# Six of 16 scan states in the turned layout, and the states dealt anew over the steps

### Which function is being tuned?

```python
xs = jnp.stack([x1, x2, x1[:, :, ::-1], x2[:, :, ::-1]], axis=1)
x_dbl = jnp.einsum('bkdl,kcd->bkcl', xs, x_proj_w)
dts, Bsx, Csx = jnp.split(x_dbl, [R, R + N], axis=2)      # N = 16 states
delta = jax.nn.softplus(jnp.einsum('bkrl,kdr->bkdl', dts, dt_w) + dt_b[None, :, :, None])
A = -jnp.exp(A_logs).reshape(K, DI, N)                    # K = 4 directions, DI = 128
out_y = selective_scan(xs, delta, A, Bsx, Csx, Ds.reshape(K, DI))
# per position l and state n:  h = exp(delta*A[n]) * h + delta*u*B[n,l];  y = sum_n h*C[n,l] + D*u
```

### What does the change do?

Turned states go from 5 to 6, GpSimd's stay 3, VectorE's go from 8 to 7. The steps at which each kind stands are new. The preparation of the next group moves by one step: V, L, soft and sum one later, T one earlier. `KEEP_AT`, `AHEAD`, `LEAD` and `LAG` stay. The B columns of the turned states are now copied in two strided copies, since the six are not evenly spaced.

```diff
-    ON_TURN = (2, 5, 8, 11, 14)
+    ON_TURN = (1, 3, 6, 8, 11, 13)
     TURNED = len(ON_TURN)
...
-                        dve.tensor_copy(b_cols[:, q, :, :, :],
-                                        rows[:, :, :, ON_TURN[0]:ON_TURN[-1] + 1:ON_TURN[1] - ON_TURN[0]])\
-                           .then_inc(st["cols"], 1)
+                        for half in range(2):
+                            last = dve.tensor_copy(b_cols[:, q, :, :, half::2],
+                                                   rows[:, :, :, ON_TURN[half]:ON_TURN[half + 4] + 1:5])
+                        last.then_inc(st["cols"], 1)
...
-            ON_POOL = (1, 7, 12)
+            ON_POOL = (5, 10, 15)
             ON_DVE = N - len(ON_POOL) - TURNED
             FETCH = 6
-            V_AT = 1.5
-            L_AT = 4.5
-            T_AT = 13.5
+            V_AT = 2.5
+            L_AT = 5.5
+            T_AT = 12.5
             LEAD = 4
-            SOFT_AT = 1
-            SUM_AT = 4
+            SOFT_AT = 2
+            SUM_AT = 5
             KEEP_AT = 4
             AHEAD = 6
             LAG = 4
```

### Where does the old version spend its time?

How to read it: one execution, slowest core, us unless ns; L and a number is a source line. 1 busy time by engine, 2 the same in 40 slices (tenths; PEclk the granted TensorE clock), 3 DMA queues, 4 the chain that set the end, 5 groups by cost and what they waited for, 6 DMA issues and landing times. The chain is left out here.

```text
span 11821.2 us, 127103 instructions
## 1 busy us (share of the span) xinstructions
PE 9697.8 (82%) x40424; PEld 4940.6 (42%) x40424; DVE 8726.5 (74%) x6806; ACT 6307.3 (53%) x12188; POOL 7101.7 (60%) x3732
## 2 busy tenths in 40 slices
PE   7887887788787788788778878777798988979997
PEld 3443443343343344344334334322333333329997
DVE  6996996898899699699699789855585766661112
ACT  4775774776676477577377577655343433330000
POOL 3994993897797399499289689700273645540000
PEclk8998998899999899899899999888898989889998
DMA  3664663564565366466366466500232232320001
GB/s 122 216 212 141 216 212 111 205 212 168 189 214 192 124 213 214 144 216 214 103 209 215 154 204 216 185 15 28 74 95 86 80 100 81 99 94 3 2 2 58
DMA packets 519464, 1665.85 MB, mean 141 GB/s; under 512 B 72976, under 2 KB 110832, under 8 KB 517368
## 3 DMA queue, kind: packets, MB, share of 16 engines
q1 hardware_dynamic: 463448, 1505.83, 37.6%
q0 software_dynamic: 55296, 151.07, 4.3%
HBM read 1542.11 MB, written 114.31 MB: 140 GB/s over the span
## 5 line engine op out<-in xcount | busy, mean ns | idle before, releaser
L1025 POOL TENSOR_TENSOR s_prod<-s_hs,s_cs 128x1024 f32<-128x1024 f32 x2048 | 4777.2, 2368 | 224.1 <-PE p_banks L829 139.4
L829 PE MATMUL p_banks<-s_prod,s_ident 128*128 128x512 f32 x8192 | 3878.5, 611 | 6.4 <-POOL s_prod L1025 6.0
L1712 POOL DMA_INDIRECT s_corners<-corner_table,s_index x1152 | 1176.9, 1022 | 1723.8 <-issue 1200.4
L829 PEld LDWEIGHTS p_banks<-s_prod,s_ident 128*128 128x128 f32 x8192 | 1551.4, 198 | 1538.4 <-issue 1432.6
L884 ACT ACTIVATE p_banks<-s_work,s_a_neg 128x1024 f32<-128x1024 f32 x1408 | 1563.5, 1110 | 905.3 <-DVE s_hs L999 893.9
L999 DVE TENSOR_TENSOR_SCAN s_hs<-p_banks,s_carry,s_dbu 128x1024 f32<-128x1024 f32 x768 | 1781.9, 2339 | 0.0
L906 ACT ACTIVATE s_gate<-s_gate,s_b_cols 128x128 f32<-128x128 f32 x5120 | 1616.2, 386 | 0.3
L1017 POOL TENSOR_TENSOR s_dbu_pool<-s_dbu_pool,s_work 128x1024 f32<-128x1024 f32 x384 | 907.7, 2364 | 764.3 <-DVE s_work L976 764.3
L960 DVE TENSOR_TENSOR s_dbu<-s_work,p_banks 128x1024 f32<-128x1024 f32 x1024 | 1228.4, 1200 | 47.1 <-PE p_banks L771 46.4
L999 DVE TENSOR_TENSOR_SCAN s_hs<-s_gate,s_carry,p_banks 128x1024 f32<-128x1024 f32 x480 | 1125.6, 2345 | 34.8 <-issue 31.4
L771 PE MATMUL p_banks<-s_split,s_select 96*128 96x512 bf16 x2048 | 650.3, 400 | 560.0 <-DVE s_work L950 479.9
(11 more groups left out here) (256 smaller groups left out, 12279.5 us busy)
## 6 DMA issues: line engine op xcount, KB each, us to landing
s_cs<-bc_rows SPq DMA_DIRECT2D x2048, 512.0 KB, 4.4
s_dbu_pool<-bc_rows SPq DMA_DIRECT2D x384, 512.0 KB
s_split<-bc_parts SPq DMA_DIRECT2D x384, 64.0 KB, 3.5
s_x<-x_after_layer SPq DMA_DIRECT2D x48, 512.0 KB, 5.9
s_corners<-corner_table,s_index POOLq DMA_INDIRECT x1152
corner_table<-s_corners SPq DMA_DIRECT2D x8, 2178.0 KB
s_u<-x SPq DMA_DIRECT2D x32, 512.0 KB, 5.9
gate_kept<-s_gate SPq DMA_DIRECT2D x32, 512.0 KB, 2.6
```

The lines of the kernel that those rows point to most:

```text
L829: last = pe.matmul(y_ps[:, j, :], ident[:, :], prod[:, s % PROD_BUFS, half_of(j)], start=(n == 0), stop=(n == N - 1))
L1025: pool.tensor_tensor(prod[:, s % PROD_BUFS, :], hs[:, s % STATES, :], cs[:, s % C_BUFS, :], ALU.mult)\
L1712: pool.indirect_dma_start(out=corners[:, t % CORNER_BUFS, k, :], out_offset=None, in_=table[:, :], in_offset=bass.IndirectOffsetOnAxis(ap= ...
```

### What were the times without the change?

| | before |
|---|---|
| time, median of 3 | 11828.84 us (11821.43 to 11835.87) |
| the profiled execution's own time | 11822.86 us |
| its span in the profile | 11821.2 us |
| busy, share of the span: TensorE | 9697.8 us, 82% |
| VectorE | 8726.5 us, 74% |
| ScalarE | 6307.3 us, 53% |
| GpSimd | 7101.7 us, 60% |

### What was predicted before the run?

The prediction took a loop through VectorE, GpSimd and TensorE as the bound: 33.8 us to step 14's buffer, six scans (13.6), three products (3.5) make 50.9 a group, 3.1 more; 120 groups, about 370 us; forecast 12180 us, range 12030 to 12280.

### Faster or slower?

New time over old: 1.0387, so slower.

The changed kernel takes 12287.74 us (median; 12285.62 to 12290.28), the kernel before 11831.74 us in the same rounds: 456 us more, a ratio of 1.0387 with a 95% interval of 1.0375 to 1.0400.

What follows compares the result with a forecast made beforehand.

Steps and rivals of the forecast that it cites:

- The loop through VectorE, GpSimd and TensorE: Scan stage: late scans wait for GpSimd's products, GpSimd's product of step 4 for TensorE's addition of step 0; group 50.9 us.
- GpSimd's product of step 4 starts about 9.8 us after `keep_y`, plus 0.7: Scan-stage group: start of this product, 7.5 us after keep_y starts before the change, moves to about 9.8, plus 0.7 estimated.
- The reason given, that `soft_sum` moves behind the scan of step 4: VectorE's order: soft_sum comes one scan (2.26 us) later, delaying the spread ahead of step 0's addition on TensorE.
- 0.7 us because the logarithm comes late: ScalarE: copy, softplus and turned halves crowd there, so an estimated 0.7 us was added for the logarithm.
- Step 14's buffer is the one that holds VectorE: Scan stage: ten GpSimd operations of 2.33 us stand ahead of step 14's buffer, reaching 33.8 us.
- 3.1 us a group in 120 groups, 370 us: Scan stage: each group takes 50.9 us, 3.1 more than 47.8; 120 groups give about 370 us.
- The other side, near 11675 us if GpSimd keeps ahead: Scan stage: groups fall to GpSimd's own 20 operations of 2.33 us, 46.6 us; time near 11675 us; chance of faster 0.10.

### Why was the prediction wrong in its size and in the reason it gave, and right in the loop?

The main cause of the measured 456 us is a wait inside TensorE's program order. In each group the addition of step 0 stands behind a spread (step 7) and a turn (step 6) that both wait for the scan of step 4; GpSimd's product of step 4 waits for that addition, 4.80 us in place of 1.12, and GpSimd has no slack to give: its 20 operations of 2.32 us and this wait are the group. The number that shows it: with the addition alone moved ahead of both, and all else as in the change, the kernel took 11720.18 us, 568 less than the changed kernel and 0.96% less than the kernel before.

Point by point:

- *The loop through VectorE, GpSimd and TensorE sets the group, not VectorE's work.* Right. VectorE lost a product of 1.2 us in each group, and the group grew by 3.39 us, averaged over all 128.
- *GpSimd's product of step 4 starts about 9.8 us after `keep_y`, plus 0.7.* Right in size: 10.23 in the group shown, 10.07 on average.
- *The reason given, that `soft_sum` moves behind the scan of step 4.* This step failed. With the preparation put back to the steps of before, so that `soft_sum` again followed `keep_y` at once, the kernel took 12290.36 us, no less. The turn of step 6 stands ahead of the addition, and it waits for the scan of step 4 on its own account, since it writes the banks which that scan reads. (Before the change step 5's turn stood there, which needs only the scan of step 3.) So the turn began just 0.72 us sooner after `keep_y`, and the lower clock took that back: 5.28 us from the turn's start to the product, against 4.70. The prediction named the turn as standing in the way but gave it no wait, and had no term for the clock. Only with that turn behind the addition did the preparation count: 11884.08 us with the old, 12153.77 with the new.
- *0.7 us because the logarithm comes late.* Did not happen: `soft_sum` started as soon as the scan of step 4 ended. In its place came the lower clock in the chain: the turn took 1.92 us, against 1.04 at the full clock, and from the addition's start to the product 2.99 us passed, where an addition at the full clock takes 1.96. That the start came near the predicted one is in this part luck.
- *Step 14's buffer is the one that holds VectorE.* It was mostly step 10's: VectorE stood 276 us in all ahead of its scan in 120 groups (2.28 us in the one shown), and 40 us ahead of step 14's. The length of the group came out near all the same (51.2 us in the stretch between 300 and 850, for a predicted 50.9), because GpSimd's operations and its wait set it either way.
- *3.1 us a group in 120 groups, 370 us.* The mis-sized term, and the main reason the time lies 8 us above the range. From one scan of step 4 to the next such scan, a group takes 51.2 us on average in place of 47.5 (the predicted 50.9 in place of 47.8, which was the stretch from 300 to 850 alone): 3.7 us in each of 120 groups, 445 us. The beginnings of the eight stages gave 11 us back, which makes the 434 of scan time. The last sum of each stage came 3.3 us later, 27 us for which the prediction had no term. Besides, 370 on 11829 makes 12199, and 12180 was forecast.
- *The other side, near 11675 us if GpSimd keeps ahead.* The run with the addition first shows that this side was real and what stood before it: 11720.18 us, with GpSimd busy for 548.44 of 550 us.

What stays open: how the loss divides between waiting and clock, as no run kept the clock up during the wait. In the changed kernel the spread, turn and addition ran about 2 us longer than at the full clock (start to start 0.82 against 0.43, 1.71 against 0.88, and 2.99 against some 2.2 from the addition's start to the product's, the last an estimate from an addition of 1.96). But the clock was low there before the change too, so not all of this is new. An estimate from one group of each kernel: from `keep_y` to the addition's start went from 3.82 to 7.24 us, 1.16 of it the slower spread and turn; from there to the product went from 3.70 to 2.99. So of the 2.71 us by which the product starts later, some 2.3 are waiting and 0.4 the clock. The rest of the longer wait, 0.97 us, is GpSimd coming to that product sooner after `keep_y` (5.43 us in place of 6.40). The later preparation cannot be had on the old deal, where the engines then block each other, so its share is known on the new deal alone.

### What carries over to other kernels?

When two engines are both nearly full, taking work from one may pay nothing until the waits of the other are gone, as here; add up the fuller one's own work for a period and look for the wait that makes up the rest. In an engine with program order, ask of each instruction ahead of the critical one what it waits for, and of all of them: here two stood in front, and removing the wait of one of them left the time as it was. Dealing work anew over the steps also deals the order in which an engine meets its waits, so the order wants to be dealt anew with it.

### What did the runs show of the hardware?

TensorE's granted clock fell around waits of a few microseconds. In the changed kernel's group shown it was 1.00 until TensorE went idle, 0.50 (1.2 GHz) when it resumed after 4.75 us without work, still 0.50 between 678 and 679 us, and 1.00 again between 680 and 681. In the kernel before, TensorE resumed at 685.95 after 3.89 us idle with the clock still at 1.00, and it fell behind that: 1.00 between 686 and 687, 0.66 between 687 and 692. With the addition first on the old deal it was 0.56 in the 3.3 us behind 2.85 us idle. After only 1.46 us, with the addition first on the new deal, it stayed at 1.00, and over 300 to 850 us it is 1.00 there against 0.93 in the changed kernel and 0.95 before.

The Trainium skill, in "TensorE: Matmul & The Clock Gate", section "HAM oscillation — how this bites in real kernels", describes the same pattern for a loop that waits on transfers: the engine goes back to the lower clock in the wait and begins each next burst cold, every time. The changed kernel's trace agrees, with 0.50 just behind the wait; in the kernel before, the burst began at 1.00 and the clock fell about a microsecond into it. Here the wait is for another engine, and the slow burst is on the critical chain.
